# Gate and experts of a graph network in one stage, with a second sort beside them

## What was changed

The three stages and the first sort change as follows.

- First sort: twelve tiles (not eight) are projected ahead of the turns, then two tiles behind every odd turn (not two behind every turn). The bias is split in three bf16 rows, by ScalarE and GpSimd, moved by DMA to three partitions, and added by one bf16 product over three rows in place of an f32 product over one.
- `stage_gate` and `stage_experts` become one stage. The second sort begins beside the gate; the choice of the experts stands in VectorE's program behind level 5 of the sort, and the counts of the sort stand in TensorE's behind all logits. The weights of experts 0 and 1 are loaded before the scatter has ended. Two turns come ahead of expert 0, three in each expert after it, the last in expert 4; the fields of the sort follow in expert 5.
- `stage_combine` has room for all 25 gathered tiles, and six VectorE operations a group of five tiles.

```diff
 def stage_sort_and_project(nc, c, sem, weights, dram):
+    FIRST = 12
...
+                sp.wait_ge(bias_split, 4)
+                for k in range(3):
+                    sp.dma_start(bias_rows[k:k + 1, :], bias_parts[:, k, :]).then_inc(bias_rows_in, 16)
...
+                pool.wait_ge(bias_ready, 3)
+                bs.link(nc.gpsimd.tensor_tensor(bias_rest[:, :], whole_bias[:, :], bias_parts[:, 0, :], ALU.subtract))
+                bs.link(nc.gpsimd.tensor_copy(bias_parts[:, 1, :], bias_rest[:, :]))
+                bs.link(nc.gpsimd.tensor_tensor(bias_parts[:, 2, :], bias_rest[:, :], bias_parts[:, 1, :], ALU.subtract))
...
+                nc.scalar.activation(bias_parts[:, 0, :], whole_bias[:, :], ACT.Copy).then_inc(bias_ready, 1)
...
-                        nc.tensor.matmul(out, c.ones[0:1, :], whole_bias[:, lo:hi], start=True, stop=False)
+                        nc.tensor.matmul(out, one_rows[:, :], bias_rows[:, lo:hi], start=True, stop=False)
...
+                pe.wait_ge(bias_rows_in, 48)
                 project(0)
                 sort_counts_tensor(nc, pe, c, s, b)
-                for t in range(1, 8):
+                for t in range(1, FIRST):
                     project(t)
+                tile = FIRST
                 for m in range(SORT_TURNS):
                     sort_turn_tensor(nc, pe, c, s, b, m, sort_source(b, m))
-                    for t in range(8 + 2 * m, min(TB, 10 + 2 * m)):
-                        project(t)
+                    if m % 2:
+                        for t in range(tile, min(TB, tile + 2)):
+                            project(t)
+                        tile += 2
...
-def stage_gate(nc, c, sem, dram, weights):
+def stage_experts(nc, c, sem, dram, weights):
...
             def _(pool):
+                pool.wait_ge(placed, 1)
+                pool.wait_ge(cleared, BLANKS * 16)
+                for t in range(NT):
+                    nc.gpsimd.indirect_dma_start(out=dram.buf, out_offset=bass.IndirectOffsetOnAxis(
+                        ap=c.place[:, 0, t:t + 1], axis=0), in_=h[:, t, :], in_offset=None).then_inc(sent, 16)
...
             def _(sp):
+                load_weights(0)
+                load_weights(1)
+                sp.wait_ge(sent, NT * 16)
+                load_tokens(0)
+                load_tokens(1)
...
             def _(pe):
+                turn(0)
+                for t in range(TB):
+                    turn(t + 1)
+                    pe.wait_ge(gT_ready, t + 1)
+                    for k in range(C2):
+                        last = nc.tensor.matmul(pG[:, t, :], gT[t % 2][:, k, :], gw[:, k, :], start=k == 0,
+                                                stop=k == C2 - 1)
+                    last.then_inc(logits_done, 1)
+                sort_counts_tensor(nc, pe, c, s, b)
+                pe.wait_ge(chosen, 1)
...
+                for m in range(2):
+                    sort_turn_tensor(nc, pe, c, s, b, m, sort_source(b, m))
                 for e in range(EX):
...
                     for f in range(FC):
-                        if e > 1 and f == FC // 2:
-                            turn_keys()
+                        if f == FC // 2:
+                            turn_keys(e, 0)
+                            if e == LAST_TURN + 1:
+                                sort_ends_tensor(nc, pe, c, s, b)
...
             def _(dve):
                 def meanwhile(point):
                     if point == 5:
-                        outputs(0)
-                    elif point == 9:
-                        outputs(1)
-                    elif point >= 12 and (point - 12) % 3 == 0:
-                        outputs(2 + (point - 12) // 3)
+                        choose()
+                    for e in range(EX):
+                        if TURN_AT.get((e, 2)) == point - 10:
+                            outputs(e)
+
+                norm_vector(nc, dve, c, norm, c.x)
...
                 st = sort_vector(nc, dve, c, s, b, src_i, dst_i, None, meanwhile)
-                outputs(EX - 1)
+                outputs(LAST_TURN)
                 sorted_fields(nc, c, dve, st, s, b, 1)
+                for e in range(LAST_TURN + 1, EX):
+                    outputs(e)
...
 def stage_combine(nc, c, sem, dram):
-                    st(nc.vector.memset(kept, 0.0))
                     dve.wait_ge(weighted, (b + 1) * G)
-                    st.link(nc.vector.tensor_tensor(good, whole, whole, ALU.is_equal))
-                    st.link(nc.vector.copy_predicated(kept, good, whole))
-                    st.link(nc.vector.tensor_scalar(good, kept, LIMIT, None, ALU.is_gt))
-                    st.link(nc.vector.copy_predicated(kept, good, limit[:, 0, :, :]))
-                    st.link(nc.vector.tensor_scalar(good, kept, -LIMIT, None, ALU.is_lt))
-                    st(nc.vector.copy_predicated(kept, good, limit[:, 1, :, :]))
+                    st(nc.vector.tensor_scalar(endless, mine, 0.0, 0.0, ALU.mult, ALU.not_equal))
+                    st(nc.vector.tensor_scalar(near[:, :, :], mine, 1e4, -1e4, ALU.min, ALU.max))
+                    st(nc.vector.tensor_tensor(number, mine, mine, ALU.is_equal))
                     st.sync()
-                    dve.sem_inc(cleaned, 1)
-                    x = c.x[:, b * G:(b + 1) * G, :]
-                    nc.vector.tensor_tensor(x, x, kept, ALU.add).then_inc(added, 1)
-                dve.wait_ge(added, NT // G)
+                    st.link(nc.vector.copy_predicated(mine, endless, near[:, :, :]))
+                    st.link(nc.vector.tensor_tensor(total[:, :, :], x, mine, ALU.add))
+                    st.link(nc.vector.copy_predicated(x, number, total[:, :, :]))
```

More of the change, by code:

```diff
@@ L535, in stage_sort_and_project @@
         whole_bias = sb("bqkv_whole", [1, 3 * D], F32)
+        bias_rest = sb("bqkv_rest", [1, 3 * D], F32)
+        bias_parts = sb("bqkv_parts", [1, 3, 3 * D], BF16)
+        bias_rows = sb("bqkv_rows", [3, 3 * D], BF16)
+        one_rows = sb("one_rows", [3, P], BF16)
         hn = sb("hn", [P, 2, D], F32)
@@ L553, in stage_sort_and_project @@
         bias_ready = sem(T + "bias_ready")
+        bias_split = sem(T + "bias_split")
+        bias_rows_in = sem(T + "bias_rows_in")
         norm = NormSemaphores(sem, T)
@@ L1516, in _ @@
                 tile_pipeline(pe, step)
-def stage_gate(nc, c, sem, dram, weights):
-    T = "gate_"
+def stage_experts(nc, c, sem, dram, weights):
+    T = "moe_"
     EX = EXPERTS
-    gate_w, gate_b, b1 = weights
+    gate_w, gate_b, b1_d, w1_d, w2_d, b2_d = weights[0:6]
+    edges_d = weights[6:8]
+    A = CAPW // P
+    ZR = 4
+    BLANKS = EX * CAPW // (ZR * P)
     with ExitStack() as ctx:
@@ L1535, in stage_gate @@
         b1_rows = sb("b1_rows", [EX * FC, P], F32)
-        hT = [sb(f"hT{u}", [P, C2, P], F32) for u in range(2)]
-        zeros = sb("zeros", [P, 8 * D], F32)
+        gT = [sb(f"hT{u}", [P, C2, P], F32) for u in range(2)]
+        zeros = sb("zeros", [P, ZR * D], F32)
         lg = sb("logits", [P, TB, EX], F32)
@@ L1540, in stage_gate, with by_tile @@
         tmp = sb("tmp", [P, TB, EX], F32)
-        before = sb("before_tile", [P, EX, TB], F32)
+        ahead = sb("upto_tile", [P, EX, TB], F32)
         col = sb("columns", [P, 8, TB], F32)
[L1543 to L1548, removed]
+        w1 = [sb(f"w1_{u}", [P, C2, FF], F32) for u in range(2)]
+        w2 = [sb(f"w2_{u}", [P, FC, D], F32) for u in range(2)]
+        b2 = [sb(f"b2_{u}", [P, D], F32) for u in range(2)]
+        xe = [sb(f"x_{u}", [P, A, D], F32) for u in range(2)]
+        xT = sb("xT", [P, C2, CAPW], F32)
+        hT = sb("hidden", [P, FC, CAPW], F32)
+        y = [sb(f"y_{u}", [P, A, D], F32) for u in range(2)]
+        carve = Carved(c.q_place)
+        b = SortBuffers(carve, ps)
+        edges = [carve(n, [P, EW], I32) for n in ("dst_again", "src_again")]
+        pX = ps("pX", [P, CAPW], F32)
+        pH = [ps(f"pH{u}", [P, CAPW], F32) for u in range(2)]
+        pY = [ps(f"pY{i}", [P, 2, D], F32) for i in range(2)]
+        pT = [pH[u][:, 0:D] for u in range(2)]
+        def by_tile(bank):
+            return bank.rearrange("p (t e) -> p t e", e=EX)
+        pG = by_tile(pX[:, 0:TB * EX])
+        pC, pN = (by_tile(pY[i][:, :, :].rearrange("p a d -> p (a d)")[:, 0:TB * EX]) for i in range(2))
+        pB = pY[0][:, 0, 0:EX * FC]
+        gate_loaded = sem(T + "gate_loaded")
         zeroed = sem(T + "zeros_made")
@@ L1551, in stage_gate @@
         norm = NormSemaphores(sem, T)
-        hn_ready = sem(T + "h_ready")
-        hT_psum = sem(T + "h_transposed")
-        hT_ready = sem(T + "hT_ready")
+        h_ready = sem(T + "h_ready")
+        gT_psum = sem(T + "h_transposed")
+        gT_ready = sem(T + "hT_ready")
         logits_done = sem(T + "logits_done")
@@ L1563, in stage_gate @@
         sent = sem(T + "h_sent")
[L1565 to L1644, removed]
-                    for out in (h[:, t, :], hn[:, u, :]):
```

(192 more changed lines are left out.)

58 lines of the change are left out of this document (18 added, 40 removed).

## The program it belongs to

```python
x = x + L0_gnn(layernorm(x), edges, edge_type)  # q, k, v with bias, segment softmax
x = x + L0_ffn(layernorm(x))                    # 8 experts, one chosen for each node:
    # logits = x @ gate_w + gate_b; idx = argmax; pos = rank of the node in its expert
    # buf[idx, pos] = x if pos < C; hmid = relu(buf @ w1 + b1); ybuf = hmid @ w2 + b2
    # y = nan_to_num(ybuf[idx, min(pos, C - 1)] * prob * kept, nan=0, posinf=1e4, neginf=-1e4)
x = x + L1_gnn(layernorm(x), src, dst)          # the roles of src and dst swapped
x = x + L1_ffn(layernorm(x))                    # the upper half of the nodes by a weight
```

## Where the time went without the edit

| | us |
|---|---|
| median of 3 runs (2581.01 to 2597.95) | 2587.07 |
| the profiled execution, its own time | 2588.4 |
| its span | 2586.7 |
| VectorE, TensorE, ScalarE, GpSimd busy | 1901.5, 1826.6, 1455.0, 1001.9 |
| sort and project, from its first VectorE operation to the first of the attention | 24.34 to 260.42 |
| gate, from its first DMA to the last scatter's issue | 1064.01 to 1154.98 |
| experts, from the first memset to the first operation of the combining | 1160.41 to 1457.17 |
| combining, from there to the next stage | 1457.17 to 1521.09 |

### One profiled run, no edit

How to read it: one execution, slowest core, us unless ns; L and a number is a source line. 1 busy time by engine, 2 the same in 40 slices (tenths; PEclk the granted TensorE clock), 3 DMA queues, 4 the chain that set the end, 5 groups by cost and what they waited for, 6 DMA issues and landing times. The chain is left out here.

```text
span 2586.7 us, 39092 instructions
## 1 busy us (share of the span) xinstructions
PE 1826.6 (71%) x8961; PEld 1203.3 (47%) x8961; DVE 1901.5 (74%) x3786; ACT 1455.0 (56%) x5241; POOL 1001.9 (39%) x1064
## 2 busy tenths in 40 slices
PE   4992588878788753227999219577777777558998
PEld 1441455555555532224666206355555555434656
DVE  5667799999999848516454678799999999660690
ACT  1230389999999953421222113399999999724222
POOL 1330766666666500030000320677777777102000
PEclk9896788999999878558999659799999999887899
DMA  2110777777777801114321112677777777310001
GB/s 75 41 53 14 246 217 233 233 226 229 227 231 232 186 28 36 66 53 140 102 102 59 43 39 93 220 225 224 220 221 220 222 221 208 68 39 0 25 16 34
DMA packets 153532, 347.17 MB, mean 134 GB/s; under 512 B 32004, under 2 KB 64325, under 8 KB 152709
## 3 DMA queue, kind: packets, MB, share of 16 engines
q0 software_dynamic: 72800, 237.30, 31.1%
q1 hardware_dynamic: 80549, 107.76, 13.2%
HBM read 315.79 MB, written 29.17 MB: 133 GB/s over the span
## 5 line engine op out<-in xcount | busy, mean ns | idle before, releaser
L963 POOL DMA_INDIRECT L_att_ring<-kv_table,other_node x880 | 861.1, 979 | 538.2 <-issue 237.7
L1237 ACT ACTIVATE L_att_ring<-L_att_ring 128x64 f32<-128x64 f32 (+1 forms) x3520 | 803.3, 319 | 0.1
L1318 PE MATMUL L_att_pA<-L_att_ring,L_att_oh 128*128 128x260 f32 (+1 forms) x1760 | 520.1, 439 | 165.0 <-DVE L_att_ring L1122 64.7
L1318 PEld LDWEIGHTS L_att_pA<-L_att_ring,L_att_oh 128*128 128x128 f32 x1760 | 349.9, 214 | 288.0 <-issue 237.6
L1280 PE MATMUL L_att_pQ<-q_place,L_att_ohT 128*128 x2640 | 390.5, 295 | 45.4 <-issue 25.0
L1280 PEld LDWEIGHTS L_att_pQ<-q_place,L_att_ohT 128*128 128x128 bf16 x2640 | 253.9, 104 | 159.0 <-issue 98.1
L1029 DVE TENSOR_TENSOR L_att_ring<-L_att_pQ,L_att_ring 128x1024 f32<-128x1024 f32 x220 | 267.0, 1214 | 22.3 <-DMA L_att_ring<-kv_table,other_node 14.4
L1038 DVE TENSOR_REDUCE L_att_s<-L_att_ring 128x16 f32<-128x1024 f32 (+1 forms) x220 | 265.8, 1208 | 0.5
L1136 DVE TENSOR_TENSOR sums<-L_att_pA,sums 128x260 f32 (+1 forms) x440 | 185.3, 421 | 60.5 <-PE L_att_pA L1318 38.5
L1223 ACT ACTIVATE L_att_oh<-iota,low_of_node 128x128 f32<-128x128 f32 x664 | 209.6, 386 | 0.0
L1016 DVE TENSOR_TENSOR L_att_ring<-L_att_ring,L_att_pR 128x1024 f32<-128x1024 f32 x110 | 133.3, 1211 | 39.1 <-DMA L_att_ring<-kv_table,other_node 39.0
(11 more groups left out here) (385 smaller groups left out, 2691.0 us busy)
## 6 DMA issues: line engine op xcount, KB each, us to landing
L_att_rows<-low_of_edge SPq DMA_DIRECT2D x112, 256.0 KB
experts_w<-in_L_ffn_w SPq DMA_DIRECT2D x16, 1024.0 KB
L_att_rows<-type_of_edge SPq DMA_DIRECT2D x56, 256.0 KB
L_att_ring<-kv_table,other_node POOLq DMA_INDIRECT x880
kv_table<-L_qkv SPq DMA_DIRECT2D x52, 256.0 KB, 2.0
L_att_starts<-segment_starts SPq DMA_DIRECT2D x336, 4.0 KB
expert_in<-gate_zeros SPq DMA_DIRECT2D x4, 1024.0 KB
experts_x<-expert_in SPq DMA_DIRECT2D x8, 512.0 KB
```

The costliest lines, as they stand in the source:

```text
L963: nc.gpsimd.indirect_dma_start(out=ring[:, sl % RING, 0:2 * D], out_offset=None, in_=dram.kv, in_offset=bass.IndirectOffsetOnAxis(ap=c.oth ...
L1237: last = nc.scalar.activation(v, v, ACT.Copy, scale=ring[:, i, 2 * D + h:2 * D + h + 1])
L1318: last = nc.tensor.matmul(pA[gp % 2][:, :], oh[j][:, i, :], ring[:, gq % RQ * QUAD + i, D:2 * D + H], start=i % 2 == 0, stop=i % 2 == 1)
```

## A guess before measuring

The prediction took three stretches, each bound by a different engine, to set the time: first sort, gate and experts, combining. It summed 2587 - 23 - 20 - 10 = 2534 us, range 2508 to 2565.

## On the chip

Change in run time: -2.3%.

The changed kernel takes 2525.78 us (median of 4 runs, 2523.53 to 2531.66) against 2584.91 us before: a ratio of 0.9766, with an interval of 0.974 to 0.9792. The profiled execution, the slowest of the four, took 2531.66 us; its span is 2529.6 us, 57.1 us less than before.

| stretch | before, us | after, us | change |
|---|---|---|---|
| begin to the first VectorE operation of the attention | 260.42 | 233.82 | -26.6 |
| first attention and its output, to the first DMA of the gate | 803.59 | 808.29 | +4.7 |
| gate and experts, to the first gather of the combining | 393.51 | 376.04 | -17.5 |
| combining, to the first DMA of the next stage | 63.57 | 48.34 | -15.2 |
| the rest | 1065.6 | 1063.1 | -2.5 |

A forecast was written before the change was run, and what follows sets the result against it.

The forecast's parts named there:

- First sort, forecast 23 us: First sort: tiles only behind turns with long VectorE stretches, and no f32 bias products, were to gain 23 us.
- 12 us against the 35: First sort: against 35 us of avoidable wait stood twelve tiles ahead of the first turn and bias rows through GpSimd and DMA.
- the other side: Whole kernel: low TensorE clock in the first sort and a slowed scatter, together about 2600 us; slower was given 0.03.
- a pair of tiles takes twice its time and eats that gain: First sort: if TensorE keeps its low clock there, a pair takes twice its time and eats the 23 us gain.
- Gate and experts, forecast 20 us: Joined gate and experts: second sort done inside expert 4, its fields off the path and the counts' wait gone, 20 us.
- about 12 us later: Gate: the choice of experts waits behind five sorting levels, which wait for the counts behind all logits, about 12 us later.
- The preloaded weights and the missing stage change: Gate and experts: these were to give back the choice's 12 us delay, so the experts begin near 1174 us.
- the 17 us of sorted fields in the tail: End of the experts: 17 us of fields between the last output and the combining were to leave the path.
- Combining, forecast 10 us: Combining: six VectorE operations a group instead of eight, then gathers bind; 64 us become about 54, 10 us gained.
- the 25 gathers, 1.61 us each plus 0.30, bind instead: Combining: once VectorE's groups are shorter, the gathers were to set the time, about 54 us.
- 3 us a group: Combining: VectorE's group was to fall from 11 us to 8 with six operations instead of eight.
- The second way to the other side: Scatter: if slowed by the sorting beside it like the combining's gathers, the experts begin 16 us late or more.

## Afterwards

### Why the prediction was right, and where a step failed

The kernel was forecast at 2534 us, in a range of 2508 to 2565, and took 2525.78. The gain is the sum of three parts that have little to do with each other, and in the profiled executions they measure 26.6, 17.5 and 15.2 us. The largest is the first sort, and with it the main cause of the measured time is that VectorE no longer stands still for TensorE there: its waits at the turns that the old order kept behind two tiles fell from 43.7 to 7.5 us.

*First sort, forecast 23 us, measured 26.6.* A turn is a transpose of the keys by TensorE, for which VectorE waits. The forecast held that VectorE loses 35 us because two projected tiles stand between a turn and the next one, which it asks for soon after, and that moving the tiles behind the turns with a long VectorE stretch, with a cheaper bias, makes them nearly fit. That is what came about: a pair of tiles takes 9.0 to 9.7 us there, and VectorE waits 1.2 to 2.6 us at the turns behind one. The forecast set 12 us against the 35 without working them out, and the traces show 3.0 us up to the counts, 4.5 us more up to the first turn, and 4.3 us more at the turns behind pairs.

But the forecast counted two causes as one, and each brings little by itself. With the old order and the cheap bf16 bias the attention begins 6.9 us earlier than before; with the new order and the f32 bias it begins 18.1 us later; with both, 26.6 us earlier. The link is TensorE's clock. In the old order TensorE was busy without a break from 119 to 195 us, and its granted clock was 1.00, the level of 2.4 GHz. In the new order it pauses 1.7 to 6.8 us ahead of every odd turn and falls to half speed, the level of 1.2 GHz, for part of the pair of tiles that follows: in the changed kernel the first tile's four products took 3.2 to 3.8 us, the second tile's 1.98 us. With the f32 bias one pair took 16.8 us. The bf16 bias, 18.1 us in all where f32 took 50.2 in the kernel before, leaves the pair short enough to fit even so. That the clock was the cause of the loss with the f32 bias, and not the amount of work, was shown by filling the pauses with products of no use: the kernel fell from 2571.5 to 2540.2 us, at a granted clock of 0.91 to 1.00 between 155 and 215 us where it had been 0.67 to 0.72. The Trainium skill, in "TensorE: Matmul & The Clock Gate", section "What's actually happening", says that the slow state is the default and that activity lifts it; these traces agree.

The forecast had named this as the way in which the time could end on the other side ("a pair of tiles takes twice its time and eats that gain"). It happens in part in the changed kernel too, whose granted clock is 0.79 to 0.89 over these turns; the cheap bias is what kept it from eating the gain. The forecast had not worked out whether a pair would fit at the low clock, and to that extent the near hit is luck. The clock was also part of the wait that the forecast put down to the two tiles alone: the longest, 15.9 us, stood behind a pair that took 17.0 us, after a pause of 5.1 us, where the next pairs took 9.7. And the 2600 us that the forecast gave for the other side do not follow from its terms: without the 23 us of this stage, and with the experts 16 us late, the sum is 2573.

*Gate and experts, forecast 20 us, measured 17.5.* The choice of the experts was to come about 12 us later, behind five levels of sorting: the scatter began 11.7 us later within the stage. The preloaded weights and the missing stage change were to give that back, with the experts beginning some 110 us after the stage's start: they began after 110.3 us (112.2 before), since from the last issue of the scatter to the first product it is now 6.3 us, not 21.2. Which of the two brought it was not tried. The gain was to be the 17 us of sorted fields in the tail, between the last output and the first gather. This term was too large: the tail shrank from 18.0 to 5.4 us, by 12.6. The store of the last expert's output and the barrier remain in it, which the forecast had not counted. With the fields put back behind the last output, the tail was 18.1 us again. Some 3 us more came from the experts themselves (260.3 us from the first product to the last output, 263.3 before), which fits that TensorE no longer waits 3.9 us for the sort's counts there.

*Combining, forecast 10 us, measured 15.2.* Here a step failed: "the 25 gathers, 1.61 us each plus 0.30, bind instead". They don't. VectorE's groups of 7.85 us follow each other without a gap, and a gather takes 1.19 us. VectorE sets the pace, as it did before at 11 us a group, and the forecast's own 3 us a group, from 11 to 8, give 15 us for the five groups. The 1.61 us were taken for a property of the gather, but were measured beside the eight operations and the waits for a ring of ten tiles; the forecast carried a duration over to a stage whose other engine it had just changed. With that ring put back and the six operations kept, a gather took 1.28 us and the combining 51.0 us, against 62.6 before and 47.2 in the changed kernel: the operations are 11.6 us of the gain, the room for all tiles 3.8. Which of the changed operations had slowed the gathers was not tried.

*What the sum did not have.* The first attention took 4.7 us longer than before, 808.3 us after 803.6, though its code is the same. In the five experiments it took 805.6 to 809.7 us; against one profile of before this is not settled.

### What to carry to other kernels

Moving an engine's work into another's gaps also moves its pauses: look at the granted clock on both sides of the move. Here four products that took TensorE 1.98 us at full clock took 3.78 us behind a pause of 4.4 us, and an order that fits at full clock (a pair with the f32 bias in 9.7 us) did not fit at half (16.8 us). When one term of a sum is a duration taken beside another engine's work, ask whether the change alters that neighbour before the term is kept. Work taken out of a stage's tail is worth what the tail loses (here 12.7 us), less what it costs where it goes (1.7 us).

### What the runs showed of the hardware

Three things had not been expected. TensorE with more to do can finish sooner: useless products in its pauses took 31 us off the kernel with the f32 bias.

VectorE's sorting steps are slower beside GpSimd's element-wise work. Timeline of the changed kernel, while GpSimd splits the projected tiles:

```profile
71.40 0.42 DVE L360 TENSOR_TENSOR L_keys<-L_keys 128x256 f32<-128x256 f32 x1
...
71.75 0.94 POOL L616 TENSOR_TENSOR L_rest<-L_qkv,q_place 128x256 f32<-128x256 f32 x1 [1.60 <-ACT L_qkv L665]
72.20 0.78 DVE L360 TENSOR_TENSOR L_keys<-L_keys 128x256 f32<-128x256 f32 x1
...
72.89 0.61 DVE L361 TENSOR_TENSOR L_keys<-L_keys 128x256 f32<-128x256 f32 x1
```

A step of 0.42 us takes 0.61 to 0.78 us there. From the counts until it asked for the first turn VectorE needed 50.6 us, after 46.1 before; eleven of GpSimd's splits ran beside the sort, not seven. The other traces go the same way: with seven or eight splits in this stretch (both kernels with the f32 bias in the new order, and the old order with the bf16 bias) it took 46.0 to 46.9 us, with eleven or twelve 50.3 to 50.6. This was read from the traces and not tried by itself. The Trainium skill, in "SBUF — State Buffer", section "SBUF: two separate sides", says that VectorE and GpSimd take turns at a shared pair of ports when a VectorE operation has two inputs in SBUF and GpSimd reads SBUF; this trace agrees, in that the steps beside GpSimd's operations are the long ones.

And the scatter's issues, with the sort beside them, took 0.97 to 1.21 us each, against 0.97 to 1.02 us before, with VectorE idle: 32.1 us from the first issue to the last, not 30.7. The second way to the other side that the forecast named, a scatter slowed to the 1.61 us of the gathers in the old combining, did not come about.
